# Moving the last block's silu products and their low parts from GpSimd to VectorE, with a new step table for that block

## The chip, the cores and the metric

The kernel runs on one core of one Trainium2 chip. The metric is the time of one launch on the device, in microseconds; the kernel before takes 1065.32 us (median of 3 runs, 1065.0 to 1065.61).

## The reference

128 graphs of 128 nodes with 128 features go through two residual layers. The first is a gated graph network of five steps with a GRU cell; the second is a sum over neighbours, a two-layer perceptron with an RMS norm and a silu between its layers. Cut to its core:

```python
h = relu(layernorm(x))                       # layer 1
for l in range(5):
    agg = einsum('bij,bid->bjd', adj != 0, h @ weight[l])
    h = gru_cell(agg, h, w_ih, w_hh, b_ih, b_hh)
x = x + h * mask
h = relu(layernorm(x))                       # layer 2
agg = epsilon * h + adj @ h
u = silu(rmsnorm(agg @ W1 + b1) * rms_weight)    # 512 wide, silu(a) = a * sigmoid(a)
x = x + u @ W2 + b2
```

## The kernel before

The 128 graphs are taken in 32 blocks of 4 (512 columns, `COLS`). Blocks go round robin to three streams `s`; each stream runs the five GRU steps of its block (`layer`), and then the block's second layer (`tail`), which overlaps with the GRU steps of the other streams. The order on each engine's queue is written out ahead of time: `schedule` walks time steps, and the tables `AT_LAYER`, `AT_TAIL` and `AT_LAST` give each operation the time step at which it is put on its queue. All engines' code goes through the same walk, so a table entry sets only the order on an engine, never a delay; what an operation waits for is a semaphore. Operations of the same time step and the same tail stand in the order in which the engine's `tail` function has them.

`AT_LAST` is the table of the tail of the last block alone (m = 31, `COUNT - 1`). The last two blocks are 30 and 31. Block 30's tail still uses `AT_TAIL`, and the two tails interleave at the end with no GRU work beside them. To let both be open at once, block 31 (and 29) has a second set of buffers (k = 1), which are tiles of the third stream that has ended. So in the rows the names of block 31 are those of other things: its four `normed` tiles are called rgate, reset_hn, npre, ncand; its `sigm` tiles nmix, first_state, w_in (w1_in), rms_w_rows; its `active_parts` state_parts, node_parts, first_node_parts, first_state_parts; its `sum_parts` agg_parts, its gram_prod state, its x1_b2 w_in. Block 30 has the plain names. Its projection accumulates in b_p, block 31's in b_g2.

A tail, in the order of its data: the state is turned (`back`), VectorE makes x1 and its statistics, GpSimd the power of the variance, ScalarE the normalised values; TensorE sums over neighbours (`sums`), ScalarE and VectorE take the result apart into a high and a low fp16 part (`sums_hi`, `sums_lo`); a Gram matrix gives the RMS norm (`gram`, `gram_prod`, `mean_sq`, `mean_sq_read`, and GpSimd's `pow_ms`), which `rows` spreads over the partitions by a transpose and ScalarE copies (`copy_rows`). Then for each of four chunks c of the 512 hidden features: TensorE's `chunk{c}` (3 matmuls), VectorE's `norm{c}`, ScalarE's `sigmoid{c}`, the product `silu{c}`, ScalarE's high part `hi{c}`, the low part `lo{c}`, and TensorE's `project{c}` (8 matmuls on the high part, 4 on the low). VectorE's `out` adds the residual, and SyncE stores. In the kernel before GpSimd makes `silu{c}` and `lo{c}` of every block.

Of the kernel before, what the change touches and what calls it, by code (L numbers as in the profile page):

```python
# [83 lines left out]
    w1_rms=1, load_res0=5, load_x0=17,  # L84
)
AT_LAST = dict(
    back=0, sums=25, gram=37, mean_sq=37, rows=48, chunk0=48, chunk1=51, chunk2=59, chunk3=64, project0=75,
    project1=87, project2=111, project3=123, spread1=0, relu1=9, sums_hi=20, copy_rows=43, sigmoid0=44, sigmoid1=49,
    sigmoid2=58, sigmoid3=91, hi0=70, hi1=97, hi2=116, hi3=121, x1=0, stats1=1, seen1=2, moments1=7, sums_lo=41,
    gram_prod=41, mean_sq_read=41, norm0=43, norm1=44, norm2=56, norm3=114, out=118, silu0=59, silu1=66, silu2=105,  # L90
    silu3=111, x1_b2=26, pow1=5, pow_ms=39, lo0=101, lo1=102, lo2=120, lo3=125, load_res=96, store=96, ln1_hi=12,
    ln1_lo=13,
)


def gnn_pair_kernel(nc, x, adj, nodemask, gru_weight, w_ih, w_hh, b_ih, b_hh,
# [22 lines left out]
    with ctx:  # L119
# [230 lines left out]

        FINAL = [(2, FULL - 2), (0, FULL - 1), (1, FULL - 1), (2, FULL - 1), (0, FULL), (1, FULL)]

        def own_set(m):

            return 1 if is_first(m, COUNT - 1) or is_first(m, COUNT - 3) else 0
# [139 lines left out]
        @block.gpsimd  # L495
        def _(pool):
            pool.memset(ident[:, :], 0.0).then_inc(ident_zero, 1)
            pool.memset(ones[:, :], 1.0)
            pool.memset(minus_half[:, :], -0.5)
            pool.wait_ge(ident_zero, 1)  # L500
            pool.affine_select(out=ident[:, :], in_=ident[:, :], compare_op=ALU.not_equal, fill=1.0, base=0,
                               pattern=[[-1, P]], channel_multiplier=1).then_inc(consts_ready, 1)
            pool.wait_ge(consts_ready, 1)

            def rstd(k, o):
                pool.wait_ge(var_ready[k], o + 1 if k == 0 else 2 * o + 1)
                pool.tensor_tensor(ln_rstd[k][:, :], ln_var[k][:, :], minus_half[:, :], ALU.pow)\  # L507
                    .then_inc(rstd_ready[k], 1)
                if k > 0:
                    pool.wait_ge(var_ready[k], 2 * o + 2)  # L510
                    pool.wait_ge(rstd_ready[k], 2 * o + 1)
                    pool.tensor_tensor(ln_shift[k - 1][:, :], ln_minus_mean[k - 1][:, :], ln_rstd[k][:, :], ALU.mult)\
                        .then_inc(rstd_ready[k], 1)

            def join_state0(s, n):
                if not is_first(n, 0):

                    pool.wait_ge(zh_ready[s], LAYERS * (n - 1) + 1)
                pool.wait_ge(state0_parts_ready[s], 16 * n + 16)
                pool.tensor_tensor(state0[s][:, :], state0_parts[s][:, HI, :], state0_parts[s][:, LO, :], ALU.add)\  # L520
                    .then_inc(state0_ready[s], 1)

            def layer(s, n, l, q):
                if at_layer(q, "state_lo"):
                    new = state_parts[s] if l < LAYERS - 1 else final_parts[s]
                    pool.wait_ge(h_hi[s], LAYERS * n + l + 1)
                    pool.tensor_tensor(new[:, LO, :], state[s][:, :], new[:, HI, :],  # L527
                                       ALU.subtract).then_inc(h_lo[s], 1)

            def tail(s, n, q, nxt):  # L530
                m = order(s, n)
                k, o = own_set(m), turn_in_set(m)
                if in_tail(m, q, "x1_b2"):

                    if k == 0 or o > 0:
                        pool.wait_ge(xout_ready[k], o + 1 - k)
                    pool.wait_ge(x1_ready[k], o + 1)
                    pool.tensor_tensor(x1_b2[k][:, :, :], x1[k][:, :, :],
                                       b2_rows[:, :].unsqueeze(1).to_broadcast([P, GRAPHS, D]), ALU.add)\
                        .then_inc(x1b2_ready[k], 1)  # L540
                if in_tail(m, q, "pow1"):
                    rstd(1 + k, o)
                if in_tail(m, q, "ln1_lo"):
                    pool.wait_ge(ln1_hi[k], o + 1)
                    pool.tensor_tensor(ln1_parts[k][:, LO, :], ln_out[1 + k][:, :, :].rearrange("p g d -> p (g d)"),  # L545
                                       ln1_parts[k][:, HI, :], ALU.subtract).then_inc(ln1_lo[k], 1)
                if in_tail(m, q, "pow_ms"):
                    pool.wait_ge(ms_ready[k], o + 1)
                    pool.tensor_tensor(rms[k][:, :], mean_sq[k][:, :], minus_half[:, :], ALU.pow)\  # L549
                        .then_inc(rms_ready[k], 1)  # L550
                for c in range(CHUNKS):
                    if in_tail(m, q, f"silu{c}"):

                        pool.wait_ge(sigm_ready[k], CHUNKS * o + c + 1)
                        pool.tensor_tensor(normed[c][k][:, :], normed[c][k][:, :], sigm[c][k][:, :], ALU.mult)\  # L555
                            .then_inc(active_ready[k], 1)
                    if in_tail(m, q, f"lo{c}"):
                        pool.wait_ge(active_hi[k], CHUNKS * o + c + 1)
                        pool.tensor_tensor(active_parts[c][k][:, LO, :], normed[c][k][:, :],  # L559
                                           active_parts[c][k][:, HI, :], ALU.subtract).then_inc(active_lo[k], 1)  # L560

            def prepare(s, n, q):
                if at(q, "pow0"):
                    rstd(0, order(s, n))
                if at(q, "state0"):
                    join_state0(s, n)

            def begin(s, n, q):
                m = order(s, n)
                if at(q, "w1_rms") and is_first(m, 1):  # L570
                    pool.wait_ge(late_loaded, 16 * 2)
                    pool.wait_ge(rows_loaded, 16 * 3)
                    pool.tensor_tensor(w1_rms[:, :], w1_in[:, :], rms_w_rows[:, :], ALU.mult).then_inc(w1_scaled, 1)
                if at(q, "add_eps"):
                    if is_first(m, 0):
                        pool.wait_ge(dve_made, EPS_READY)
                    else:

                        pool.wait_ge(adj_lo, m)
                    pool.wait_ge(adj_loaded[s], 16 * n + 16)  # L580
                    pool.tensor_tensor(adj_eps[:, :, :], adj_in[s][:, :, :],  # L581
                                       eps_ident[:, :].unsqueeze(1).to_broadcast([P, GRAPHS, N]), ALU.add)\
                        .then_inc(adj_added, 1)
                if at(q, "adj_lo"):
                    pool.wait_ge(adj_hi, m + 1)
                    pool.tensor_tensor(adj_parts[:, LO, :], adj_eps[:, :, :].rearrange("p g d -> p (g d)"),
                                       adj_parts[:, HI, :], ALU.subtract).then_inc(adj_lo, 1)

            rstd(0, 0)
            schedule(pool, layer, tail, prepare, begin)  # L590
# [140 lines left out]
        def _(dve):  # L731
# [113 lines left out]
            def tail(s, n, q, nxt):  # L845
# [35 lines left out]
                for c in range(CHUNKS):  # L881
                    if in_tail(m, q, f"norm{c}"):

                        if c == 0:
                            dve.wait_ge(rows_ready[k], o + 1)
                        dve.wait_ge(chunk_done[k], CHUNKS * o + c + 1)
                        dve.scalar_tensor_tensor(out=normed[c][k][:, :], in0=chunk_bank(m, c)[:, :], scalar=b1_scaled[:, c:c + 1],  # L887
                                                 in1=rms_rows[k][:, :], op0=ALU.add, op1=ALU.mult)\
                            .then_inc(normed_ready[k], 1)
                if in_tail(m, q, "out"):  # L890

                    dve.wait_ge(stored[s], 16 * n + 16)
                    dve.wait_ge(x1b2_ready[k], o + 1)
                    dve.wait_ge(out_done[k], o + 1)
                    dve.scalar_tensor_tensor(out=xout[s][:, :, :],
                                             in0=tail_p[k][:, :].rearrange("p (g d) -> p g d", g=GRAPHS),
                                             scalar=1.0 / (ACTIVE_SCALE * WEIGHT_SCALE), in1=x1_b2[k][:, :, :],
                                             op0=ALU.mult, op1=ALU.add).then_inc(xout_ready[k], 1)
# [302 lines left out]
```

## Time and profile before

| | |
|---|---|
| median of 3 runs | 1065.32 us (1065.0 to 1065.61) |
| the profiled execution | 1064.19 us |
| its span in the trace | 1062.4 us |
| mean granted TensorE clock over the span | 0.987 of full speed |
| PE, DVE, ACT, POOL busy | 94%, 89%, 75%, 73% of the span |

The span runs from the first to the last instruction in the trace; 1.8 us of the profiled execution lie around it. PE is TensorE, DVE VectorE, ACT ScalarE, POOL GpSimd, SP SyncE. The shares are means over the whole span; the change touches the last 40 us only, so the trace of that stretch is what counts here.

### The profile page before, as it was taken

What the parts mean: (1) busy time and instruction counts of PE and PEld (TensorE: products, weight loads), DVE (VectorE), ACT (ScalarE), POOL (GpSimd) and SP (SyncE); (2) the same over time, 40 slices, a digit from 0 to 9 for tenths busy, and PEclk for the clock granted to TensorE, in tenths of its full rate; (3) what the DMA queues carried; (4) which work ended last, traced back from release to release, by engine and by line L of the source; (5) the groups of instructions that cost most, each with busy time, mean ns of one, the idle gap of its engine ahead of it and who ended that gap; (6) DMA issues with size and microseconds to landing.
All of it is one profiled execution on the core that took longest, in us unless ns stands there. A gap on an engine that the chain in (4) does not pass through costs nothing.

```text
span 1062.4 us, 21917 instructions
## 1 busy us (share of the span) xinstructions
PE 1002.8 (94%) x7254; PEld 568.3 (53%) x7254; DVE 944.4 (89%) x2070; ACT 797.8 (75%) x1486; POOL 779.3 (73%) x712
## 2 busy tenths in 40 slices
PE   5898999999999999999999999999999999998965
PEld 2444555555555555555555555555555555554533
DVE  5889999999999999999999999999999999987752
ACT  3667777778877877887787788778778877776734
POOL 2434777778878777887877788787778878777847
PEclk9999999999999999999999999999999999999978
DMA  6443344335334433433443343344334334322210
GB/s 161 80 91 79 71 91 100 78 69 102 81 79 93 95 79 69 99 79 79 94 94 79 73 95 79 79 96 92 79 74 94 79 70 88 80 52 62 42 36 20
DMA packets 277992, 85.81 MB, mean 81 GB/s; under 512 B 209984, under 2 KB 277696, under 8 KB 277952
## 3 DMA queue, kind: packets, MB, share of 16 engines
q1 hardware_dynamic: 277952, 85.32, 36.6%
q8 instruction: 20, 0.33, 0.1%
q14 instruction: 20, 0.16, 0.1%
HBM read 26.81 MB, written 8.39 MB: 33 GB/s over the span
## 4 chain that ended last, share of the span: by engine, by line
POOL 43%; issue 21%; PE 21%; DVE 10%; ACT 3%; POOLq 1%; DMA 0%; DVEq 0%; ACTq 0%
POOL normed L555 10%; POOL active_parts L559 10%; PE b_g L991 9%; POOL state_parts L527 6%; POOL ln_rstd L507 4%; PE b_a L991 3%; POOL rms L549 3%; POOL first_state L520 3%; POOL ln_parts L545 3%; POOL final_parts L527 2%; PE b_a L1002 2%; POOL adj_eps L581 2%; DVE ln_out L786 2%; DVE agg_parts L805 1%; DVE npre L818 1%
## 5 line engine op out<-in xcount | busy, mean ns | idle before, releaser
L991 PE MATMUL b_g<-state_parts,w_state 128*128 128x512 f16 x1152 | 323.5, 379 | 9.3 <-DVE reset_hn L811 8.0
L991 PE MATMUL b_g<-agg_parts,w_agg 128*128 128x512 f16 x960 | 249.1, 379 | 3.9 <-DVE agg_parts L805 3.3
L527 POOL TENSOR_TENSOR state_parts<-state,state_parts 128x512 f16<-128x512 f32 x128 | 148.5, 1160 | 99.9 <-ACT state_parts L662 99.4
L654 ACT ACTIVATE ncand<-npre,bih_in 128x512 f32<-128x512 f32 x160 | 115.4, 721 | 80.1 <-DVE npre L818 79.3
L991 PEld LDWEIGHTS b_g<-state_parts,w_state 128*128 128x128 f16 x1152 | 106.4, 98 | 115.6 <-DVE reset_hn L811 19.5
L555 POOL TENSOR_TENSOR normed<-normed,sigm 128x512 f32<-128x512 f32 x120 | 153.1, 1276 | 12.0 <-ACT sigm L691 11.9
L991 PEld LDWEIGHTS b_g<-agg_parts,w_agg 128*128 128x128 f16 x960 | 92.7, 100 | 109.4 <-DVE agg_parts L805 13.8
L559 POOL TENSOR_TENSOR active_parts<-normed,active_parts 128x512 f16<-128x512 f32 x120 | 139.3, 1162 | 1.0 <-ACT active_parts L695 1.0
L991 PE MATMUL b_a<-agg_parts,w_agg 128*128 128x512 f16 x480 | 130.4, 381 | 0.0
L811 DVE SCALAR_TENSOR_TENSOR reset_hn<-b_g,hn_bias,rgate 128x512 f32<-128x512 f32 x160 | 119.4, 746 | 11.2 <-PE b_g L991 10.5
L645 ACT ACTIVATE rgate<-b_g,gate_bias 128x512 f32<-128x512 f32 x160 | 108.7, 679 | 20.0 <-PE b_g L991 19.9
L662 ACT ACTIVATE state_parts<-state 128x512 f16<-128x512 f32 x128 | 80.5, 629 | 47.3 <-DVE state L837 47.3
L837 DVE SCALAR_TENSOR_TENSOR state<-nmix,b_a 128x512 f32<-128x512 f32 x160 | 109.8, 687 | 6.1
L818 DVE TENSOR_TENSOR npre<-b_a,reset_hn 128x512 f32<-128x512 f32 x160 | 109.5, 684 | 2.5
L805 DVE TENSOR_TENSOR agg_parts<-b_a,agg_parts 128x512 f16<-128x512 f32 x160 | 108.9, 680 | 3.0 <-ACT agg_parts L640 2.9
L640 ACT ACTIVATE agg_parts<-b_a 128x512 f16<-128x512 f32 x160 | 94.3, 590 | 21.7 <-PE b_a L1002 17.8
L831 DVE SCALAR_TENSOR_TENSOR nmix<-b_g,ncand 128x512 f32<-128x512 f32 x160 | 109.0, 681 | 0.0
L650 ACT ACTIVATE b_g<-b_g,gate_bias 128x512 f32<-128x512 f32 x160 | 103.2, 645 | 1.8 <-PE b_g L991 0.5
L825 DVE TENSOR_TENSOR b_a<-b_g,state 128x512 f32<-128x512 f32 x128 | 88.8, 694 | 16.5 <-ACT b_g L650 16.3
L887 DVE SCALAR_TENSOR_TENSOR normed<-b_q,b_scaled,rms_rows 128x512 f32<-128x512 f32 x118 | 88.0, 746 | 13.8 <-PE b_q L991 8.4
L991 PE MATMUL b_q<-sum_parts,w 128*128 128x512 f16 x354 | 96.6, 382 | 2.4 <-DVE normed L887 2.0
L1135 PE MATMUL b_p<-w,active_parts 128*128 128x128 f16 x1440 | 95.6, 219 | 0.1
(180 smaller groups left out, 1774.9 us busy)
## 6 DMA issues: line engine op xcount, KB each, us to landing
xin<-in_x_dram SPq DMA_DIRECT2D x32, 256.0 KB, 3.1
adj_in<-in_adj_dram SPq DMA_DIRECT2D x32, 256.0 KB, 2.9
out_dram<-xout SPq DMA_DIRECT2D x32, 256.0 KB, 3.4
xres<-in_x_dram SPq DMA_DIRECT2D x30, 256.0 KB, 3.0
node_parts<-state_parts SPq DMA_TRANSPOSE x256, 2.5
w_in<-in_L_gnn_W_dram SPq DMA_DIRECT2D x2, 256.0 KB, 3.2
adjT_parts<-adj_parts SPq DMA_TRANSPOSE x32, 4.0
w1T<-in_x_dram SPq DMA_DIRECT2D x2, 256.0 KB, 3.0
```

Source lines behind the costliest of these rows:

```text
L527: pool.tensor_tensor(new[:, LO, :], state[s][:, :], new[:, HI, :], ALU.subtract).then_inc(h_lo[s], 1)
L555: pool.tensor_tensor(normed[c][k][:, :], normed[c][k][:, :], sigm[c][k][:, :], ALU.mult)\
L559: pool.tensor_tensor(active_parts[c][k][:, LO, :], normed[c][k][:, :], active_parts[c][k][:, HI, :], ALU.subtract).then_inc(active_lo[k], 1)
L645: act.activation(rgate[s][:, :], b_g[s][:, :], ACT.Sigmoid, bias=gate_bias[:, RST:RST + 1], scale=1.0 / GATE_SCALE).then_inc(r_ready[s], 1)
L650: act.activation(zgate[s][:, :], b_g[s][:, :], ACT.Sigmoid, bias=gate_bias[:, UPD:UPD + 1], scale=1.0 / GATE_SCALE).then_inc(z_ready[s], 1)
L654: act.activation(ncand[s][:, :], npre[s][:, :], ACT.Tanh, bias=bih_in[:, NEW:NEW + 1], scale=1.0 / GATE_SCALE).then_inc(n_ready[s], 1)
L805: dve.tensor_tensor(agg_parts[s][:, LO, :], b_a[s][:, :], agg_parts[s][:, HI, :], ALU.subtract)\
L811: dve.scalar_tensor_tensor(out=reset_hn[s][:, :], in0=b_g[s][:, :], scalar=hn_bias[:, 0:1], in1=rgate[s][:, :], op0=ALU.add, op1=ALU.mult)\
L818: dve.tensor_tensor(npre[s][:, :], b_a[s][:, :], reset_hn[s][:, :], ALU.add)\
L831: dve.scalar_tensor_tensor(out=nmix[s][:, :], in0=zgate[s][:, :], scalar=-1.0, in1=ncand[s][:, :], op0=ALU.add, op1=ALU.mult).then_inc(nmi ...
L837: dve.scalar_tensor_tensor(out=state[s][:, :], in0=nmix[s][:, :], scalar=-STATE_SCALE, in1=zstate[s][:, :], op0=ALU.mult, op1=ALU.add)\
L991: ins = pe.matmul(out[:, :], w[:, wp, g * P:(g + 1) * P], parts[:, ap, :], start=(first and k == 0), stop=(last and k == len(which) - 1))
```

## The change

For block 31 `silu{c}` and `lo{c}` are left out of GpSimd's code and stand in VectorE's, behind `norm{c}` and ahead of `out`, with the same waits and signals. Their operands stay the same. Every entry of `AT_LAST` may change, which reorders block 31's steps against block 30's on each engine.

```diff
 AT_LAST = dict(
-    back=0, sums=25, gram=37, mean_sq=37, rows=48, chunk0=48, chunk1=51, chunk2=59, chunk3=64, project0=75,
-    project1=87, project2=111, project3=123, spread1=0, relu1=9, sums_hi=20, copy_rows=43, sigmoid0=44, sigmoid1=49,
...
+    back=0, sums=33, gram=38, mean_sq=40, rows=50, chunk0=45, chunk1=45, chunk2=50, chunk3=57, project0=69,
+    project1=69, project2=94, project3=100, spread1=0, relu1=6, sums_hi=22, copy_rows=41, sigmoid0=50, sigmoid1=53,
...
+        def by_dve(m):
+
+            return is_first(m, COUNT - 1)
+
...
-                    if in_tail(m, q, f"silu{c}"):
+                    if not by_dve(m) and in_tail(m, q, f"silu{c}"):
...
-                    if in_tail(m, q, f"lo{c}"):
+                    if not by_dve(m) and in_tail(m, q, f"lo{c}"):
...
+                for c in range(CHUNKS):
+                    if by_dve(m) and in_tail(m, q, f"silu{c}"):
+
+                        dve.wait_ge(sigm_ready[k], CHUNKS * o + c + 1)
+                        dve.tensor_tensor(normed[c][k][:, :], normed[c][k][:, :], sigm[c][k][:, :], ALU.mult)\
+                            .then_inc(active_ready[k], 1)
+                    if by_dve(m) and in_tail(m, q, f"lo{c}"):
+                        dve.wait_ge(active_hi[k], CHUNKS * o + c + 1)
+                        dve.tensor_tensor(active_parts[c][k][:, LO, :], normed[c][k][:, :],
+                                           active_parts[c][k][:, HI, :], ALU.subtract).then_inc(active_lo[k], 1)
```

The first place is TensorE's queue where block 31's mean square has been made. Before, from the matmuls of the mean square (b_a from ones) on, `rows` (b_g from ident) comes first, then `chunk0`, two projections of block 30, and `chunk1`:

```order
L1103 MATMUL b_a<-ones,state 128x1 x3
L1110 MATMUL b_g<-ident,rms 128x128 [waits rms_ready1]
L1110 MATMUL b_g<-ident,rms 128x128 x3
L991 MATMUL b_a<-agg_parts,w 128x512 [waits ms_ready1]
L991 MATMUL b_a<-agg_parts,w 128x512 x2
L1135 MATMUL b_p<-w,active_parts 128x128 [waits active_hi0,rows_ready0]
```

In the changed kernel, at the same place (line numbers are 14 higher on TensorE):

```order
L1117 MATMUL b_a<-ones,state 128x1 x3
L1005 MATMUL b_a<-agg_parts,w 128x512 [waits ms_ready1]
L1005 MATMUL b_a<-agg_parts,w 128x512 x2
L1005 MATMUL b_g<-agg_parts,w 128x512 x3
L1124 MATMUL b_g<-ident,rms 128x128 [waits rms_ready1]
L1124 MATMUL b_g<-ident,rms 128x128 x3
L1005 MATMUL b_a<-agg_parts,w 128x512 x3
L1149 MATMUL b_p<-w,active_parts 128x128 [waits active_hi0,rows_ready0]
```

`chunk0` and `chunk1` of block 31 have moved ahead of `rows`, and `chunk2` ahead of block 30's first projection. `chunk3`, which was behind all four projections of block 30, now stands behind two of them.

The second place is VectorE's queue from block 31's first norm (rgate) to the end. Before:

```order
L887 SCALAR_TENSOR_TENSOR rgate<-b_a,b_scaled,rms_rows 128x512 [waits chunk_done1,rows_ready1]
L887 SCALAR_TENSOR_TENSOR reset_hn<-b_g,b_scaled,rms_rows 128x512 [waits chunk_done1]
L887 SCALAR_TENSOR_TENSOR npre<-b_a,b_scaled,rms_rows 128x512 [waits chunk_done1]
L895 SCALAR_TENSOR_TENSOR xout<-b_p,x_b 128x512 [waits out_done0,x1b2_ready0,stored0]
L887 SCALAR_TENSOR_TENSOR ncand<-b_a,b_scaled,rms_rows 128x512 [waits chunk_done1]
L895 SCALAR_TENSOR_TENSOR xout<-b_g,w_in 128x512 [waits out_done1,x1b2_ready1,stored1]
```

In the changed kernel, from the fourth norm on:

```order
L891 SCALAR_TENSOR_TENSOR ncand<-b_a,b_scaled,rms_rows 128x512 [waits chunk_done1]
L898 TENSOR_TENSOR rgate<-rgate,nmix 128x512 [waits sigm_ready1]
L898 TENSOR_TENSOR reset_hn<-reset_hn,first_state 128x512 [waits sigm_ready1]
L909 SCALAR_TENSOR_TENSOR xout<-b_p,x_b 128x512 [waits out_done0,x1b2_ready0,stored0]
L902 TENSOR_TENSOR state_parts<-rgate,state_parts 128x512 [waits active_hi1]
L898 TENSOR_TENSOR npre<-npre,w_in 128x512 [waits sigm_ready1]
L898 TENSOR_TENSOR ncand<-ncand,rms_w_rows 128x512 [waits sigm_ready1]
L902 TENSOR_TENSOR node_parts<-reset_hn,node_parts 128x512 [waits active_hi1]
L902 TENSOR_TENSOR first_node_parts<-npre,first_node_parts 128x512 [waits active_hi1]
L902 TENSOR_TENSOR first_state_parts<-ncand,first_state_parts 128x512 [waits active_hi1]
L909 SCALAR_TENSOR_TENSOR xout<-b_g,w_in 128x512 [waits out_done1,x1b2_ready1,stored1]
```

The eight products and low parts have come onto this queue, and block 30's `out` (xout from b_p) stands between the second and the third of them.

The third place is VectorE's queue ahead of that, where block 30's four norms (normed) and block 31's `sums_lo` (agg_parts), `gram_prod` (state) and `mean_sq_read` stand. In the changed kernel:

```order
L891 SCALAR_TENSOR_TENSOR normed<-b_a,b_scaled,rms_rows 128x512 [waits chunk_done0]
L871 SCALAR_TENSOR_TENSOR agg_parts<-b_a,agg_parts 128x512 [waits sums_hi1]
L878 SCALAR_TENSOR_TENSOR state<-b_g,gram_bias,w_rms 128x512 [waits tail_stage1]
L891 SCALAR_TENSOR_TENSOR normed<-b_q,b_scaled,rms_rows 128x512 [waits chunk_done0]
L883 TENSOR_SCALAR mean_sq<-b_a,minus_b_norm,b_norm_eps 128x4 [waits tail_stage1]
```

Block 30's fourth norm (from b_q), which stood ahead of agg_parts, is now behind `gram_prod` of block 31.

## Rows read from the trace of the kernel before

**Rows 1.** The page: the span, and busy time of each engine.

```profile
span 1062.4 us, 21917 instructions
PE 1002.8 (94%) x7254; PEld 568.3 (53%) x7254; DVE 944.4 (89%) x2070; ACT 797.8 (75%) x1486; POOL 779.3 (73%) x712
```

**Rows 2.** The chain that ended last, its last steps: start us, us, engine and line.

```profile
1053.29 1.22 POOL npre L555
1054.51 1.22 POOL ncand L555
1056.90 1.90 PE b_g L1135 x16
```

**Rows 3.** Timeline of POOL, 1041 to 1058 us: start us, us, instruction, idle before.

```profile
1041.68 1.02 POOL L549 TENSOR_TENSOR rms<-mean_sq,minus_half 128x4 f32<-128x4 f32 x1 [0.25 <-DVE mean_sq L879]
...
1043.79 1.27 POOL L555 TENSOR_TENSOR normed<-normed,sigm 128x512 f32<-128x512 f32 x1
1045.01 2.28 POOL L559 TENSOR_TENSOR active_parts<-normed,active_parts 128x512 f16<-128x512 f32 x2
1047.25 1.27 POOL L555 TENSOR_TENSOR rgate<-rgate,nmix 128x512 f32<-128x512 f32 x1
...
1056.80 1.15 POOL L559 TENSOR_TENSOR first_state_parts<-ncand,first_state_parts 128x512 f16<-128x512 f32 x1
```

**Rows 4.** Timeline of DVE, 1037 to 1060 us.

```profile
1037.60 0.74 DVE L887 SCALAR_TENSOR_TENSOR normed<-b_q,b_scaled,rms_rows 128x512 f32<-128x512 f32 x1
...
1039.42 0.75 DVE L874 SCALAR_TENSOR_TENSOR state<-b_g,gram_bias,w_rms 128x512 f32<-128x512 f32 x1 [0.48 <-PE b_g L1097]
1041.32 0.28 DVE L879 TENSOR_SCALAR mean_sq<-b_a,minus_b_norm,b_norm_eps 128x4 f32<-128x4 f32 x1 [1.15 <-PE b_a L1103]
1045.26 0.75 DVE L887 SCALAR_TENSOR_TENSOR rgate<-b_a,b_scaled,rms_rows 128x512 f32<-128x512 f32 x1 [3.65 <-PE b_a L991]
...
1050.13 0.74 DVE L887 SCALAR_TENSOR_TENSOR ncand<-b_a,b_scaled,rms_rows 128x512 f32<-128x512 f32 x1
1058.94 0.69 DVE L895 SCALAR_TENSOR_TENSOR xout<-b_g,w_in 128x512 f32<-128x512 f32 x1 [8.06 <-PE b_g L1135]
```

**Rows 5.** Timeline of PE, 1042 to 1059 us.

```profile
1042.76 1.11 PE L1110 MATMUL b_g<-ident,rms 128*128 128x128 f32 x4 [1.47 <-POOL rms L549]
1043.66 1.49 PE L991 MATMUL b_a<-agg_parts,w 128*128 128x512 f16 x3
1044.94 1.80 PE L1135 MATMUL b_p<-w,active_parts 128*128 128x128 f16 x24
...
1053.35 0.40 PE L1135 MATMUL b_g<-w,node_parts 128*128 128x128 f16 x4 [0.61 <-POOL node_parts L559]
...
1057.30 1.49 PE L1135 MATMUL b_g<-w,first_state_parts 128*128 128x128 f16 x12
```

**Rows 6.** Windows: stretch, its us, busy us of each engine, PEclk, DMA share, GB/s.

```profile
1040.00:1042.00 2.00, 1.05 (x8) 0.97 (x8) 0.46 (x2) 0.81 (x2) 1.75 (x3) 1.00 0.00 0
1042.00:1044.00 2.00, 1.24 (x5) 1.00 (x6) 0.00 (x0) 0.19 (x2) 2.00 (x3) 0.54 0.00 0
1044.00:1046.00 2.00, 2.00 (x17) 1.36 (x16) 0.74 (x1) 1.14 (x2) 2.00 (x2) 0.61 0.00 0
...
1056.00:1058.00 2.00, 1.10 (x11) 1.10 (x12) 0.00 (x0) 0.40 (x1) 1.96 (x2) 0.50 0.00 0
```

**Rows 7.** Timeline of ACT: the copy of block 31's rows.

```profile
1043.91 0.60 ACT L687 ACTIVATE rms_rows<-b_g 128x512 f32<-128x512 f32 x1 [1.81 <-PE b_g L1110]
```

**Rows 8.** Timeline of DVE: two neighbours without a wait; both operands in SBUF (last row).

```profile
1001.64 0.69 DVE L818 TENSOR_TENSOR npre<-b_a,reset_hn 128x512 f32<-128x512 f32 x1
1002.25 0.74 DVE L887 SCALAR_TENSOR_TENSOR ncand<-b_a,b_scaled,rms_rows 128x512 f32<-128x512 f32 x1
...
11.57 0.69 DVE L756 TENSOR_TENSOR first_state_parts<-first_state,first_state_parts 128x512 f16<-128x512 f32 x1 [1.54 <-ACT first_state_parts L612]
```

**Rows 9.** Timeline of SP's queue, 1056 us to the end: the last store.

```profile
1059.65 0.37 SPq L454 DMA_DIRECT2D out_dram<-xout  x1
```

More of the change, by code:

```diff
@@ L86 @@
 AT_LAST = dict(
-    back=0, sums=25, gram=37, mean_sq=37, rows=48, chunk0=48, chunk1=51, chunk2=59, chunk3=64, project0=75,
-    project1=87, project2=111, project3=123, spread1=0, relu1=9, sums_hi=20, copy_rows=43, sigmoid0=44, sigmoid1=49,
[L89 to L92, printed above, removed]
+    back=0, sums=33, gram=38, mean_sq=40, rows=50, chunk0=45, chunk1=45, chunk2=50, chunk3=57, project0=69,
+    project1=69, project2=94, project3=100, spread1=0, relu1=6, sums_hi=22, copy_rows=41, sigmoid0=50, sigmoid1=53,
+    sigmoid2=68, sigmoid3=69, hi0=70, hi1=79, hi2=84, hi3=90, x1=7, stats1=7, seen1=14, moments1=14, sums_lo=37,
+    gram_prod=38, mean_sq_read=41, norm0=46, norm1=51, norm2=62, norm3=70, out=125, silu0=70, silu1=71, silu2=92,
+    silu3=103, x1_b2=3, pow1=6, pow_ms=43, lo0=78, lo1=106, lo2=123, lo3=123, load_res=89, store=106, ln1_hi=7,
+    ln1_lo=12,
 )
```

## The prediction

> **What bounds the kernel now.** I read the page first. TensorE is busy for 94% of the span and VectorE for 89% [rows 1], and for most of the kernel any work moved onto VectorE would be suspect. But the change touches only block 31, the last one, so the shares say nothing; the question is what ends last after about 1040 us. The chain of waits says it: its last steps are two of GpSimd's products for block 31, and then TensorE's matmuls of the last projections [rows 2].
>
> GpSimd's timeline shows why. Once it has made block 30's last two low parts (two in 2.28 us, from 1045.01 to 1047.29), it makes eight operations for block 31, the first at 1047.25 and the last from 1056.80 to 1057.95 [rows 3]. That is 10.7 us for four products and four low parts of 1.27 and 1.15 us, with little idle time in it. VectorE meanwhile is through with its fourth norm at 1050.87 and then waits 8.06 us for the last projection [rows 4]. So the end is GpSimd's, and the idle engine is the one that gets the work.
>
> Behind GpSimd's last low part come TensorE's matmuls, which end at 1058.79 (the row of 12 that starts at 1057.30 [rows 5]), then VectorE's `out` at 1058.94 for 0.69 us [rows 4], and the store, issued at 1059.65 [rows 9], which lands at the span's end, 1062.4 us. The last 2.8 us are the same in both kernels.
>
> **The change, part by part.** I follow the new order from where block 31's mean square is read, 1041.32 to 1041.60 [rows 4], and add up what waits for what. What is ahead of that point I take as unmoved: the swap of `moments1` behind block 30's `sums_lo` delays block 31's norm by at most one VectorE operation, 0.69 us [rows 8], and is covered because GpSimd must do block 30's power ahead of block 31's low part in either order; without that cover it would cost up to 0.69 us. The earlier `x1_b2` on GpSimd takes a place in which GpSimd waited for a sigmoid, and is worth nothing. Block 30's fourth norm now waits for block 31's `gram_prod`: it was at 1037.60 and comes after 1039.42 + 0.75 = 1040.17, some 2.6 us later [rows 4]. With 0.75 us for itself and the sigmoid behind it (0.6 us, as ScalarE's copy of this size [rows 7]) that is ready at about 1041.5, and GpSimd takes the product that needs it only at 1043.79 [rows 3], so 2.3 us of cover are left. If the cover is gone, each microsecond costs one. On SyncE's queue nothing changes place; the store of block 31 is still the last entry.
>
> *TensorE around `rows`.* Before, `rows` waits for GpSimd's power, starts at 1042.76 and takes 1.11 us; the next instruction starts 0.90 us after it; `chunk0` then takes 1.49 us, with the next one 1.28 us after its start [rows 5]. These are prices at the low clock: the granted clock is 1.00 from 1040 to 1042 us, 0.54 and 0.61 in the two stretches after it [rows 6], a mix of the two levels (1.2 and 2.4 GHz). Low-clock price of a 512-column matmul: 1.28 / 3 = 0.43 us; at high clock half, 0.21. Now `chunk0` and `chunk1` start at 1041.64, without waiting for the power. About 0.5 us of them is still at the high clock and does two or so of the six matmuls, the other four take 1.7 us: `rows` starts at about 1043.8 instead of 1042.76, ends at 1044.9, and ScalarE's copy (0.60 us [rows 7]) ends at 1045.5. VectorE's first norm starts at about 1045.55 instead of 1045.26 [rows 4]: **0.3 us later**. The moved chunks pay back at once, since the second and third norm follow without a wait.
>
> *TensorE up to `chunk3`.* `chunk2` starts at 1044.7 (0.90 us behind `rows`), and takes about 1.15 us as the clock rises near 1045.5. Two projections of block 30 follow, 24 matmuls. One of 128 columns at the high clock: the row of 4 takes 0.40 us, the row of 12 at the low clock 1.49 us [rows 5]. With the same fixed part of about 0.17 us these give 0.056 and 0.11 us each. 24 x 0.056 = 1.34 us, so `chunk3` starts at 1047.2 and ends 0.8 us later; the fourth norm starts at 1048.05 instead of 1050.13 [rows 4].
>
> *VectorE's nine operations.* What a product with both operands in SBUF costs on VectorE, one row shows: 0.69 us [rows 8]. Neighbours on VectorE overlap: npre lasts 0.69 us but the next starts 0.61 us after it [rows 8]. I take 0.61 us each. The bounds are 0.35 below (half the row, worth 8 x 0.26 = 2 us more) and GpSimd's 1.27 above [rows 3]; all rows of VectorE at this size stand at 0.69 to 0.75. Norms take 0.67, so the first product starts at 1048.7. The ninth operation after it (block 30's `out` is the third) starts 8 x 0.61 = 4.9 us later, 1053.6, and ends at 1054.3. GpSimd's last low part ended at 1057.95. **3.65 us earlier.** Block 30's `out` needs the projections behind `chunk3`, which end at 1047.8 + 1.34 + 0.17 = 1049.3; VectorE reaches it at 1049.9, 0.6 us of cover. ScalarE makes four sigmoids and four high parts of 0.6 us each in the same stretch and stays ahead of the low parts.
>
> *TensorE's last projections.* Before, 1058.94 - 1057.95 = 1.0 us lay between the last low part and `out`, since the row of 12 ran at the low clock [rows 5, 6]. Now the low parts come 0.61 us apart, and what counts is whether TensorE keeps up. From the end of the second low part, 1053.1, it still has 4 + 12 + 12 = 28 matmuls. At the high clock they take 1.6 us, no longer than VectorE needs; then the last four end 0.4 us after 1054.3 and `out` starts at 1054.9, **4.0 us earlier**. At the low clock they take 28 x 0.11 = 3.1 us plus 0.2, end at 1056.4, and `out` starts at 1056.55, **2.4 us earlier**. If the clock were also high from 1042 to 1045.5, the six chunk matmuls, `rows` and `chunk2` would save another 1.4 us on the way to the fourth norm: 5.4 us in all. GpSimd's end before would not have moved with it, as its queue was full with block 30's work until 1047.29.
>
> Which level is granted at about 1053 us? The trace has the low level at 1042 to 1044 us and at 1056 to 1058 us, both after a stretch in which TensorE was busy about half the time (1.05 of 2 us in the row before the fall [rows 6]). In the new order TensorE idles in the same way between 1049.3 and 1053. So low is possible, but not certain. The Trainium skill ("TensorE: Matmul & The Clock Gate", What's actually happening) says that the monitor behind the gate runs freely and is not reset by a kernel's start. By that, the moments of the level changes in rows 6 need not be those of another execution. With the levels at the moments of rows 6 the sum is -2.4 us; with the rule, anything from -2.4 to -5.4.
>
> I take **3.8 us**, between the two ends, nearer the high-clock end price of 4.0. The profiled execution took 1064.19 us, 1.13 less than the median of 1065.32, on which the forecast stands: 1061.5 us. Against the profiled execution it is 1060.4 us.
>
> **The rivals.**
>
> *TensorE becomes the bound.* If the low level is kept through from 1042 us, block 30's two groups of projections and the chunks cost 2.6 + 1.3 + 2.6 us in place of half that, block 30's `out` waits until about 1053 and holds six of VectorE's operations behind it: 1053.2 + 6 x 0.61 + 0.69 = 1057.5 for the end of the last low part, `out` at 1058.2, 0.7 us earlier than before. With one part of it the gain is up to 2 us. For it: 0.54 and 0.61 in rows 6. Against it: the clock rose at 1045.5 with less work than the new order puts there. Time: 1063.5 to 1064.6 us, counted as no change.
>
> *VectorE's products are not cheap.* The gain is eight times the difference between GpSimd's and VectorE's price. It falls to nothing when an operation costs 0.61 + 3.8 / 8 = 1.1 us, and the kernel is slower by 2.1 us when it costs 1.35 us, more than GpSimd's own: 1067.5 us. The mechanism would be a conflict between the two engines over SBUF, since all eight have both operands there. The one row with such operands had no GpSimd operation beside it [rows 8]. Against it: GpSimd's last operation of all is now block 30's low part, which ends at 1047.29 [rows 3], 1.4 us before VectorE's first product. The Trainium skill ("SBUF — State Buffer", Who interferes with whom) speaks against this change: a VectorE instruction with two SBUF inputs and a GpSimd instruction that reads SBUF exclude each other, and the later one is blocked. By it a product that came while GpSimd still worked would wait up to one GpSimd operation, 1.2 us; no row here shows such a meeting, and by the sum above there is none.
>
> *The products on GpSimd were not what ended last.* Then the time would stay. The chain and the 8.06 us of VectorE's wait speak against it, and I give it no chance of its own beyond the first rival's.
>
> **How the numbers follow.** About 0.2% (2.1 us) is what a measurement of this kernel can tell from no change. The forecast (2.4 to 5.4 us gained, 1059.9 to 1062.9) has 0.80, TensorE as the bound 0.15, dear products 0.05. Faster 0.80, same 0.15, slower 0.05. The range reaches 0.6 us past the forecast's own below, for a price of VectorE under 0.61, and at the top into the first rival: 1059.3 to 1063.7.
>
> **What would show it.** In the changed trace: `rows` of block 31 behind two chunks, and a first norm within 0.7 us of 1045.3; the fourth norm near 1048, two microseconds earlier; products and low parts of 0.69 us, 0.61 apart on VectorE; GpSimd idle after about 1047.3; the matmuls of the last three low parts either straight behind the low parts (0.4 us) or in one unbroken row at the low clock; `out` between 1054 and 1056.6. Wrong would be: products of over 0.8 us; a wait of VectorE at block 30's `out`; a late third product because a sigmoid or a high part of ScalarE is late; or everything shifted ahead of 1041 us, where I took the order as neutral.

## The result and the profile after

The changed kernel takes 1061.15 us (median of 7 runs, 1057.84 to 1063.61) beside 1065.02 us for the kernel before (7 runs, 1064.08 to 1065.61): ratio 0.9965, 95% interval 0.9954 to 0.9976, so 0.35% faster, 3.9 us. The forecast was 3.8. Two more sets of the same kernel gave 0.9955 (0.9942 to 0.9968) and 0.9963 (0.9948 to 0.9977), 4.9 and 4.5 us. What stands out beside the gain is the spread, 5.8 us over seven runs, where the kernel before has 1.5.

The profiled execution of the changed kernel was, at 1063.61 us, the slowest of the seven, and its span of 1061.8 us is only 0.6 below that of before. Whoever compared spans would see nothing. So I count from a mark that both have, the first of the matmuls that turn block 31's state ("the turn" below). It is at 1024.22 us in the trace of before and here:

```profile
1026.14 1.01 PE L1087 MATMUL b_a<-ident,final_parts 128*128 128x128 f16 x8 [5.70 <-POOL final_parts L531]
```

That is 1.92 us later, before anything that was changed. Most of it arises early: the first mean square of all is read at 112.89 us after and 111.22 before, 1.67 us later. The granted clock of the first 100 us is 0.95 after and 0.98 before; the first row is of after, the second of before.

```profile
0.00:100.00 100.00, 81.17 (x439) 40.34 (x439) 77.67 (x183) 56.38 (x96) 35.14 (x38) 0.95 0.48 102
```

```profile
0.00:100.00 100.00, 80.26 (x445) 39.90 (x445) 79.24 (x191) 57.88 (x101) 36.17 (x39) 0.98 0.48 104
```

The same holds between executions of the changed kernel. The next set's profiled execution has a span of 1056.5 us, 5.3 less than this one, and its turn is at 1023.36 us: 2.8 us of the 5.3 lie ahead of the turn, in code that was not changed.

From the turn on, VectorE's timeline of the changed kernel, which answers to [rows 4] and holds what was GpSimd's in [rows 3]:

```profile
1043.61 0.28 DVE L883 TENSOR_SCALAR mean_sq<-b_a,minus_b_norm,b_norm_eps 128x4 f32<-128x4 f32 x1 [0.49 <-PE b_a L1117]
1047.02 0.75 DVE L891 SCALAR_TENSOR_TENSOR rgate<-b_a,b_scaled,rms_rows 128x512 f32<-128x512 f32 x1 [3.13 <-ACT rms_rows L691]
...
1050.19 0.75 DVE L891 SCALAR_TENSOR_TENSOR ncand<-b_a,b_scaled,rms_rows 128x512 f32<-128x512 f32 x1 [1.10 <-PE b_a L1005]
1050.86 0.68 DVE L898 TENSOR_TENSOR rgate<-rgate,nmix 128x512 f32<-128x512 f32 x1
1051.46 0.68 DVE L898 TENSOR_TENSOR reset_hn<-reset_hn,first_state 128x512 f32<-128x512 f32 x1
1052.06 0.68 DVE L909 SCALAR_TENSOR_TENSOR xout<-b_p,x_b 128x512 f32<-128x512 f32 x1
...
1055.67 0.69 DVE L902 TENSOR_TENSOR first_state_parts<-ncand,first_state_parts 128x512 f16<-128x512 f32 x1
1058.34 0.69 DVE L909 SCALAR_TENSOR_TENSOR xout<-b_g,w_in 128x512 f32<-128x512 f32 x1 [1.98 <-PE b_g L1149]
```

Read down: a product costs 0.68 us and the next starts 0.60 us after it; block 30's `out` starts without a wait; the nine operations run as one row from 1050.86 to 1056.36; and then VectorE waits 1.98 us for TensorE, which had fallen behind at the low clock. GpSimd's last operation of all is block 30's last pair of low parts:

```profile
1047.29 2.28 POOL L563 TENSOR_TENSOR active_parts<-normed,active_parts 128x512 f16<-128x512 f32 x2
```

The chain of waits, which ended with GpSimd's products before [rows 2], now ends with one row of 28 matmuls, and the windows give the clock there:

```profile
1055.21 3.00 PE b_g L1149 x28
```

```profile
1054.00:1056.00 2.00, 1.03 (x15) 0.86 (x13) 2.00 (x4) 1.21 (x2) 0.00 (x0) 0.86 0.30 91
1056.00:1058.00 2.00, 2.00 (x21) 1.93 (x19) 0.35 (x1) 0.00 (x0) 0.00 (x0) 0.50 0.00 0
```

In us from the turn, with the forecast's change in the last but one column:

| | before | after | change | forecast | the same kernel again |
|---|---|---|---|---|---|
| block 31's mean square read | 17.10 | 17.47 | +0.37 | 0 | 17.67 |
| first norm | 21.04 | 20.88 | -0.16 | +0.3 | 20.58 |
| fourth norm | 25.91 | 24.05 | -1.86 | -2.1 | 22.58 |
| last low part ends | 33.73 | 30.22 | -3.51 | -3.65 | 28.99 |
| block 31's `out` | 34.72 | 32.20 | -2.52 | -2.4 or -4.0 | 29.72 |

The last column is the first experiment.

### The profile page after: what moved, and what is told of

It is laid out like the page before. It is cut to its first block, busy times and chain, and to the rows that moved or that the text cites. A ratio compares the mean times of both kernels' runs of the same rounds, so it can differ in the third digit from the quotient of the medians.

```text
span 1061.8 us, 21917 instructions
## 1 busy us (share of the span) xinstructions
PE 1006.0 (95%) x7254; PEld 570.2 (54%) x7254; DVE 949.4 (89%) x2078; ACT 798.0 (75%) x1486; POOL 770.0 (73%) x704
## 4 chain that ended last, share of the span: by engine, by line
POOL 42%; PE 23%; issue 21%; DVE 10%; ACT 3%; DMA 1%; POOLq 1%; DVEq 0%; ACTq 0%
PE b_g L1005 10%; POOL normed L559 10%; POOL active_parts L563 10%; POOL state_parts L531 6%; POOL ln_rstd L511 3%; PE b_a L1005 3%; POOL rms L553 3%; POOL first_state L524 3%; POOL ln_parts L549 2%; POOL final_parts L531 2%; PE b_a L1016 2%; DVE ln_out L790 2%; POOL adj_eps L585 2%; PE b_p L1149 1%; DVE agg_parts L809 1%
```

## Experiments

All were timed in five rounds beside the kernel before. Three launches share one set of runs of before each: 1065.2 us (17 runs, 1064.52 to 1067.55) for the first four, 1065.06 (15 runs) for the next four, 1065.11 (9 runs) for the last three. Each launch was on another chip, so what compares across launches is the ratio to before; for the changed kernel it is 0.9955 to 0.9965.

**The changed kernel again.** No edit.

> The changed kernel once more, unchanged, as the yardstick for its neighbours on this chip. Theory (the end of block 31 is on the path, and the level of TensorE's clock there decides between gains): median 3 to 4.5 us below the kernel before, and again a spread of several us between executions where the kernel before spreads over 1.5. Rival (the spread is this chip's state on one day): the spread of both kernels is alike.

Median 1060.3 us (1058.35 to 1062.53; before 1064.52 to 1067.55), ratio 0.9955 (0.9942 to 0.9968). Its profiled execution took 1058.35 us. TensorE's timeline at its end, where after had 3.00 us for the last 28 matmuls:

```profile
1043.75 1.50 PE L1149 MATMUL b_p<-w,active_parts 128*128 128x128 f16 x24
...
1051.43 0.83 PE L1149 MATMUL b_g<-w,first_node_parts 128*128 128x128 f16 x12
1052.10 0.83 PE L1149 MATMUL b_g<-w,first_state_parts 128*128 128x128 f16 x12
```

```profile
1053.08 0.69 DVE L909 SCALAR_TENSOR_TENSOR xout<-b_g,w_in 128x512 f32<-128x512 f32 x1 [0.73 <-PE b_g L1149]
```

Twelve matmuls in 0.83 us is the high clock (1.00 in every window from 1036 to 1054 us of this trace). `out` is 29.72 us after the turn, 5.0 earlier than before, where the other profiled execution had 2.5: one kernel, two gains, both inside the 2.4 to 5.4 of the forecast. Over after's seven runs the time falls with the mean granted clock, but loosely: 0.986 at 1063.61 and 0.993 at 1057.84 us, while 0.989 stands beside 1059.98 and 1062.52. On the spread the rival is partly right: the kernel before reaches over 3.0 us in its 17 runs, too. But the middle nine of those lie within 0.6 us (1064.79 to 1065.38), the middle ten of the 18 runs of the changed kernel's three sets within 2.1 (1059.97 to 1062.02). A third set, of the last launch, gave the same picture:

> The changed kernel unchanged, as the yardstick on this chip. Theory: median 4 to 5 us below the kernel before, and over its executions the time falls as the mean granted clock rises.

Median 1060.62 us (1058.87 to 1062.43), ratio 0.9963 (0.9948 to 0.9977), 4.5 below its before. `out` came 31.93 us after the turn, with the low clock at the end as in after:

```profile
1052.06 1.49 PE L1149 MATMUL b_g<-w,first_node_parts 128*128 128x128 f16 x12
```

**The table alone.** GpSimd keeps its eight operations.

```diff
         def by_dve(m):
-            return is_first(m, COUNT - 1)
+            return False
```

> The new step table, but GpSimd still makes block 31's products and low parts. Theory (GpSimd's eight operations set the end): they still start where block 30's last low part ends and take 4 x 1.22 + 4 x 1.12 = 9.4 us with no idle between, where before they took 10.7 us; so about 1 us faster than before, not more than 1.5. Rival (the table, with chunk0 and chunk1 ahead of rows and an earlier fourth norm, is the whole gain): 3 to 4 us faster, like the full change.

Median 1063.37 us, ratio 0.9982 (0.9974 to 0.9991): 1.8 us faster, more than the 1.5 I allowed and half of the rival's 3 to 4. In the profile `out` is 34.05 us after the turn, 0.7 less than before. GpSimd's row is full, from 1047.35 to the end of this one:

```profile
1047.35 1.29 POOL L559 TENSOR_TENSOR rgate<-rgate,nmix 128x512 f32<-128x512 f32 x1
...
1055.57 1.18 POOL L563 TENSOR_TENSOR first_state_parts<-ncand,first_state_parts 128x512 f16<-128x512 f32 x1
```

That is 9.4 us for the eight, as worked out; before it was 10.7 [rows 3]. But the row starts 0.5 us later from the turn than before (23.51 to 23.03 us), so its end is only 0.8 us earlier.

**The engine alone.** The changed code with the table of the kernel before, in which two numbers are moved, since the fourth norm has to stand on VectorE's queue ahead of the fourth product, which reads it, and `out` behind the last low part.

```diff
-    gram_prod=41, mean_sq_read=41, norm0=43, norm1=44, norm2=56, norm3=114, out=118, silu0=59, silu1=66, silu2=105,
+    gram_prod=41, mean_sq_read=41, norm0=43, norm1=44, norm2=56, norm3=100, out=126, silu0=59, silu1=66, silu2=105,
```

> VectorE makes block 31's products and low parts, but with the old step table; only norm3 (114 to 100) and out (118 to 126) move, since VectorE's own queue needs them ahead of and behind its products. Theory (the engine is what pays): from the third norm at 1048.1 the products follow; the fourth norm comes behind block 30's out at about 1050.6, the last low part ends at 1055.8, out starts near 1056.5: 2.3 to 2.6 us faster than before. Rival (table is the whole gain): within 0.5 us of before.

Median 1062.24 us, ratio 0.9967 (0.9955 to 0.9979): 3.0 us faster; the rival (within 0.5) falls, and the theory's 2.3 to 2.6 was short. In the profile, whose execution was the slowest of the six, the last low part ends 32.67 us after the turn and `out` starts at 33.33, 1.4 us earlier than before. With 1.8 for the table the medians make 4.8, beside 3.9 to 4.9 for both in the three sets. So both halves count. The engine seems to count for more, but the two intervals overlap. The profile shows what the table is for: the chunk matmuls of the second norm stand behind block 30's projections again,

```profile
1050.19 0.75 DVE L891 SCALAR_TENSOR_TENSOR reset_hn<-b_g,b_scaled,rms_rows 128x512 f32<-128x512 f32 x1 [1.91 <-PE b_g L1005]
...
1055.28 0.69 DVE L902 TENSOR_TENSOR node_parts<-reset_hn,node_parts 128x512 f16<-128x512 f32 x1 [0.62 <-ACT node_parts L699]
```

and VectorE waits 1.91 us ahead of it, and 0.62 us for ScalarE's high part.

**Low parts back on GpSimd,** so that the engines meet on SBUF.

```diff
-                    if not by_dve(m) and in_tail(m, q, f"lo{c}"):
+                    if in_tail(m, q, f"lo{c}"):
...
-                    if by_dve(m) and in_tail(m, q, f"lo{c}"):
-                        dve.wait_ge(active_hi[k], CHUNKS * o + c + 1)
-                        dve.tensor_tensor(active_parts[c][k][:, LO, :], normed[c][k][:, :],
-                                           active_parts[c][k][:, HI, :], ALU.subtract).then_inc(active_lo[k], 1)
```

> The changed kernel, but the four low parts of block 31 stay on GpSimd and only the four products are VectorE's, so that VectorE's operations with two SBUF operands run beside GpSimd's. Theory (VectorE's price is 0.69 us whatever GpSimd does): GpSimd's last low part ends 0.3 to 0.6 us later than VectorE's would; time within 0.5 us of the changed kernel. Rival (the two engines exclude each other on SBUF): VectorE's third and fourth product, which meet GpSimd's first two low parts, show up to 1.8 us in place of 0.69, or GpSimd's low parts 1.8 in place of 1.15, and the kernel is 1 to 2 us slower than the changed one.

The rival's lengths appeared. VectorE's products, and GpSimd's four low parts of block 31:

```profile
1046.78 0.94 DVE L898 TENSOR_TENSOR rgate<-rgate,nmix 128x512 f32<-128x512 f32 x1
1047.65 0.68 DVE L898 TENSOR_TENSOR reset_hn<-reset_hn,first_state 128x512 f32<-128x512 f32 x1
1048.25 0.68 DVE L905 SCALAR_TENSOR_TENSOR xout<-b_p,x_b 128x512 f32<-128x512 f32 x1
1048.85 1.31 DVE L898 TENSOR_TENSOR npre<-npre,w_in 128x512 f32<-128x512 f32 x1
1050.09 1.64 DVE L898 TENSOR_TENSOR ncand<-ncand,rms_w_rows 128x512 f32<-128x512 f32 x1
```

```profile
1048.46 1.16 POOL L563 TENSOR_TENSOR state_parts<-rgate,state_parts 128x512 f16<-128x512 f32 x1 [1.29 <-ACT state_parts L699]
1049.58 1.60 POOL L563 TENSOR_TENSOR node_parts<-reset_hn,node_parts 128x512 f16<-128x512 f32 x1
1051.14 1.60 POOL L563 TENSOR_TENSOR first_node_parts<-npre,first_node_parts 128x512 f16<-128x512 f32 x1
1052.70 1.15 POOL L563 TENSOR_TENSOR first_state_parts<-ncand,first_state_parts 128x512 f16<-128x512 f32 x1
```

Where nothing runs beside it a product takes 0.68 and a low part 1.15 to 1.16; beside each other they take 1.31 and 1.64, and 1.60. The starts and ends show that the engines take turns. The third product ends 0.54 us after GpSimd's first low part (1050.16 to 1049.62), the second low part 1.02 us after that product (1051.18), the fourth product 0.55 us after that low part (1051.73), and the third low part 1.01 us after the fourth product (1052.74). Each thus ends a little less than its own length after the other engine's. Block 30's `out`, which has one operand in PSUM, kept its 0.68 us beside the first low part.

`out` of block 31 is 30.88 us after the turn, 1.2 later than in the changed kernel's execution with the same high clock (29.72). About 0.9 of it are the two long low parts (2 x 0.44). Without the meetings GpSimd's four, 1.12 us apart, would have ended some 0.4 us after VectorE's, an estimate from these rows. The median, 1060.57 us, ratio 0.9952 (0.9939 to 0.9965), shows no loss beside 1060.3: a difference of this size is lost in the spread from run to run.

**Idle-time matmuls at the end,** to hold the clock up. Their results are not used.

```diff
+            def warm(bank, times):
+                for _ in range(times):
+                    pe.matmul(bank[:, :], ident16[:, :], w1[:, HI, :], start=True, stop=True)
...
                         for part, ready in ((HI, active_hi[k]), (LO, active_lo[k])):
+                            if is_first(m, COUNT - 1) and (c, part) in ((0, HI), (0, LO), (1, LO)):
+                                pe.wait_ge(normed_ready[0], CHUNKS * (COUNT - 2))
+                                warm(b_q, {(0, HI): 3, (0, LO): 2, (1, LO): 4}[c, part])
                             pe.wait_ge(ready, CHUNKS * o + c + 1)
```

> The changed kernel with 9 idle-time matmuls of 512 columns on TensorE (into b_q, which block 30 has left; results unused): 3 ahead of block 31's first projection, 2 and 4 ahead of its first two low parts. Theory (the last 28 matmuls run at the low clock in many executions because TensorE idled before): the granted clock stays at 1.00 until the last matmul and the 28 no longer run as one row of 3 us; the slow executions go, and the median falls by 1 to 1.5 us against the changed kernel. Rival (VectorE's queue sets the end at either level, the clock does not matter): same median, or later by up to 0.5 us because a low part waits behind the extra matmuls.

This profile is the closest twin of after's: the first norm is 20.88 us after the turn in both, the fourth 24.05 and 24.00. Then they part:

```profile
1054.60 0.69 DVE L902 TENSOR_TENSOR first_state_parts<-ncand,first_state_parts 128x512 f16<-128x512 f32 x1
1056.02 0.69 DVE L909 SCALAR_TENSOR_TENSOR xout<-b_g,w_in 128x512 f32<-128x512 f32 x1 [0.73 <-PE b_g L1157]
```

From the end of the last low part (1055.29) to `out` it takes 0.73 us, where after takes 1.98. The granted clock is 1.00 from 1048 to 1060 us, past TensorE's last matmul. `out` is 30.90 us after the turn, 3.8 earlier than before. So the low level at the end costs 1.25 us. That it comes from TensorE's idling between the projections fits this pair, but is not shown: all three profiles with these matmuls (this one and the two further down) have the high level at the end, but so have three of the five profiles of this order without them. The median is 1060.62 us, ratio 0.9959 (0.9945 to 0.9972), no less than that of the changed kernel: the fall of 1 to 1.5 that I expected in the median did not show, and why is open.

**Idle-time matmuls in the gap ahead of the turn,** in the changed kernel, and in the one before. The same lines go into both.

```diff
                 if in_tail(m, q, "back"):
...
+                    if is_first(m, COUNT - 1):
+                        pe.wait_ge(h_ready[0], LAYERS * (FULL + 1))
+                        warm(b_g[0], 22)
                     pe.wait_ge(h_hi[s], LAYERS * n + LAYERS)
```

> The changed kernel with 22 idle-time matmuls (512 columns, into b_g0, which block 30's GRU has left; results unused) in the gap of 5.7 us ahead of block 31's turn of the state, 22 x 0.215 = 4.7 us at the high clock. Theory (the clock falls in that gap, and the stretch of 11 us behind it, with the first chunks and the mean square of block 30, runs at 0.50 and is on the path): the granted clock is 1.00 through that stretch, the whole end moves up by 2 to 3 us. Rival (VectorE, ScalarE and GpSimd set the pace there, TensorE only waits): clock up, time within 0.7 us of the changed kernel.

> The kernel before with the 22 idle-time matmuls in the gap. Theory: the stretch behind the gap shortens as in the changed kernel, and since GpSimd's queue follows block 30's norms, the end moves up with it, 1.5 to 3 us below the kernel before. Rival (GpSimd, full with block 30's low parts and block 31's products, hides it): within 0.7 us of the kernel before.

In the changed kernel the median is 1059.09 us, ratio 0.9946 (0.9933 to 0.996). The 22 matmuls fill the gap, and block 30's mean square is read 5.7 us after the turn, not 7.6:

```profile
1017.54 4.91 PE L1024 MATMUL b_g<-w,ident 128*128 128x512 f16 x22
1023.40 0.61 PE L1095 MATMUL b_a<-ident,final_parts 128*128 128x128 f16 x8 [0.95 <-POOL final_parts L531]
```

```profile
1029.06 0.28 DVE L883 TENSOR_SCALAR mean_sq<-b_q,minus_b_norm,b_norm_eps 128x4 f32<-128x4 f32 x1 [1.15 <-PE b_q L1125]
1051.03 0.69 DVE L909 SCALAR_TENSOR_TENSOR xout<-b_g,w_in 128x512 f32<-128x512 f32 x1 [0.73 <-PE b_g L1157]
```

`out` is 27.63 us after the turn, 2.1 less than in the execution with high clock later on. The end moved up as the theory has it, but the clock did not stay up as it has it: it is 1.00 until 1030 us and 0.62 and 0.53 in the four after that. The median is 1.2 to 2 us below those of the changed kernel, but its interval overlaps theirs.

The kernel before with the same matmuls stays where it was: median 1064.37 us, ratio 0.9995 (0.9986 to 1.0004). Its `out` is 33.79 us after the turn, 0.9 less than without them, while block 30's mean square is 1.5 earlier (6.05 us after the turn). I expected 1.5 to 3, and the rival's "within 0.7" is what the median gave. GpSimd's eight operations start 1.2 us earlier from the turn than before and take 11.0 us, not 10.7: its row takes part of the gain away. In the profiles the same 22 matmuls pay 2.1 us once that work has gone and 0.9 before; the medians do not separate the two.

**Both sets.** The two edits above together.

> Both sets of idle-time matmuls. Theory: the gains of the gap (2 to 3 us) and of the end (1 to 1.5 us) add up, 6 to 8 us below the kernel before, and the spread between executions falls to about 1 us. Rival: no more than the better of the two alone.

Median 1058.46 us (1056.48 to 1059.92), ratio 0.994 (0.9927 to 0.9954): 6.6 us below before, at the theory's lower end, but the spread is 3.4 us, not 1, and the interval overlaps that of the gap alone. In its profile `out` is 28.62 us after the turn, 1.0 later than with the gap alone, and the clock is low from 1040 to 1042 us (0.50), where it was 1.00 there. That the gains add is not shown by this.

**Neighbour sums of block 31 first again.** One number.

```diff
-    back=0, sums=33, gram=38, mean_sq=40, rows=50, chunk0=45, chunk1=45, chunk2=50, chunk3=57, project0=69,
+    back=0, sums=26, gram=38, mean_sq=40, rows=50, chunk0=45, chunk1=45, chunk2=50, chunk3=57, project0=69,
```

> The changed kernel with one number of the table changed (sums 33 to 26), so that block 31's neighbour sums stand ahead of block 30's chunk2 on TensorE again, as in the kernel before. Theory (that swap, which I had not priced, is why block 31's mean square came 0.4 to 0.6 us later after the turn than before): from the turn of block 31's state to its mean square 17.0 to 17.2 us instead of 17.5 to 17.7, and the end 0.3 to 0.6 us earlier at equal clock levels. Rival (ScalarE's two sigmoids of block 30, which stand ahead of block 31's sums_hi, set it anyway): 17.4 us or more, no gain.

Block 31's mean square is read 17.03 us after the turn, as theory wanted. But in again2, the unchanged kernel of the same launch, it is 17.03 too; there `chunk2`, which stands ahead of the sums, ran at the high clock (0.81 us). The sums start 11.11 us after the turn here and 11.87 there, and yet ScalarE's `sums_hi` starts at 12.85 and 12.86, straight behind block 30's two sigmoids:

```profile
1036.15 0.58 ACT L686 ACTIVATE agg_parts<-b_a 128x512 f16<-128x512 f32 x1
```

So at the high clock the rival's sigmoids set it. The two kernels' medians are the same (1060.5 and 1060.62 us). The swap costs something only where `chunk2` is at the low clock: in after, TensorE's timeline shows

```profile
1037.42 1.29 PE L1005 MATMUL b_a<-sum_parts,w 128*128 128x512 f16 x3
1038.55 0.83 PE L1099 MATMUL b_a<-adjT_parts,ln_parts 128*128 128x128 f16 x12
```

with the sums 12.41 us after the turn, 11.19 before, and `sums_hi` waits for them past its sigmoids:

```profile
1039.42 0.60 ACT L686 ACTIVATE agg_parts<-b_a 128x512 f16<-128x512 f32 x1 [0.33 <-PE b_a L1099]
```

The swapped order was not caught in a profile with the low clock there.

**That number and both sets of matmuls.**

> That number and both sets of idle-time matmuls (22 in the gap, 9 at the end; results unused). Theory: the effects add, some 7 us below the kernel before, 0.3 to 0.6 below the version with both sets alone. Rival: no better than that version.

Median 1056.34 us (1055.9 to 1058.56), ratio 0.9923 (0.9909 to 0.9936). It is the fastest, 8.8 us below the kernel before and 4.3 below the changed kernel beside it. That is 2 us more than both sets alone had, where I expected 0.3 to 0.6; the two were run in different launches, and which part makes the rest is open. The profile does not tell: its `out` is 28.08 us after the turn, between those of the gap alone and of both sets.

## Why the prediction came out as it did

The sum gave two ends, 2.4 us with the clock low at the end and 4.0 with it high (5.4 if high throughout), and the profiled executions lie at and between them. That the first median came within 0.1 us of the 3.8 taken between is luck: the three sets of one kernel differ by 1 us.

- **GpSimd sets the end, and VectorE's idle time can take its work: shown.** Only the engine moved, 3.0 us; only the table, 1.8 us; both, 3.9 to 4.9.
- **A product or low part at 0.61 us from start to start: shown,** 0.60. The nine operations took 5.5 us, where the sum had 5.6.
- **The fourth norm 2.1 us earlier: nearly,** 1.9 in the execution with part of the low clock, 3.3 in the one without, as against 3.5 for 2.1 and the 1.4 of the clock.
- **The last projections at the low clock, 2.4 us gained in all, or 4.0 at the high one: shown.** 2.52 in after; 3.8 in its twin with the high clock at the end; 5.0 in again with the high clock from 1036 us on, for 5.4. Between the twins the term is 1.25 us, for which I had 4.0 - 2.4 = 1.6. The levels come at other moments in other executions of the same code. The stretch from 1034 to 1036 us, with the turn at 1023.36 in again (first row) and at 1023.02 in again2 (second row):

```profile
1034.00:1036.00 2.00, 2.00 (x7) 0.68 (x5) 1.41 (x2) 1.15 (x3) 0.27 (x1) 0.51 0.00 0
```

```profile
1034.00:1036.00 2.00, 2.00 (x20) 1.19 (x18) 1.96 (x3) 1.29 (x3) 0.61 (x1) 0.96 0.00 0
```

One is low to its end, the other high almost from its start. The Trainium skill ("TensorE: Matmul & The Clock Gate", What's actually happening) says that the monitor behind the gate runs freely and does not reset when a kernel starts. Level changes at other moments in other executions agree with that; that this is their reason no run shows. The levels of [rows 6] alone would have given 2.4 us; the three medians gave 3.9 to 4.9.
- **"What is ahead of that point I take as unmoved": failed, by 0.4 to 0.6 us.** I had priced the swap of `moments1`, but not that block 30's `chunk2` now stands ahead of block 31's sums. At the low clock it delays block 31's mean square by that much; at the high clock by nothing, as ScalarE's two sigmoids end later.
- **"By the sum above there is none" of the meetings with GpSimd: failed where the clock is high.** There the norms come earlier and the first product meets GpSimd's last low part. In the trace of again GpSimd's pair ends at 1046.99, and

```profile
1046.61 0.93 DVE L898 TENSOR_TENSOR rgate<-rgate,nmix 128x512 f32<-128x512 f32 x1
```

is 0.25 us longer than the others and ends 0.55 us after GpSimd. It costs 0.25 us here, and about 0.9 us with the low parts on GpSimd. The Trainium skill ("SBUF — State Buffer", Who interferes with whom) says that the two engines' shared port pair is an exclusive lock; the turns in the trace with the low parts on GpSimd agree. The rival of dear products was thus right in its mechanism, and small only because GpSimd has almost stopped by then.
- **The first norm 0.3 us later: failed in sign,** 0.2 earlier from the turn, since the fall of the clock came later than in the trace of before and the two chunks ran fast (0.82 and 0.89 us). In again2, where the second chunk took 1.49 us, it is as late as before (21.06).
- **TensorE as the bound from block 30's `out` on: not seen;** `out` of block 30 waited in no profiled execution of the changed kernel.

## What to carry to other kernels

At the end of a kernel compare the engines there, not over the span: an engine busy for 89% of the kernel can be the idle one in the last 20 us. When a term depends on the granted clock, work it out at both levels and forecast the spread as well as the middle; and align two traces at a common mark before reading a gain of a few us off them. Once the slow engine is gone from the end, matmuls that only keep TensorE busy in its gaps may be worth more than they were before: 2.1 us for 0.9 in the profiles, a difference that the medians leave open.

## What the runs showed of the hardware

A VectorE operation with two SBUF operands and a GpSimd low part take turns: where they met, the VectorE operation ended 0.54 to 0.55 us after GpSimd's, and GpSimd's 1.01 to 1.02 us after VectorE's. In length that is 0.93 to 1.64 us in place of 0.68, and 1.60 in place of 1.16. And the kernel that ends in VectorE's row and TensorE's matmuls varied more from execution to execution (the middle half of the runs within 2.1 us) than the one that ended in GpSimd's (0.6 us). Why is open: of the 5.3 us between two of its profiled executions more than half lay ahead of the turn.
